# Routing weights of a mixture of experts: one spreading matmul per block, or one per half

**Profile.** The page is one execution under the profiler, slowest core; times in us unless marked ns, Lnnn a source line. Parts: engine busy times, 40 slices in busy tenths (PEclk is TensorE's granted clock), DMA queues, the critical chain, the costliest instruction groups (busy, mean ns, idle before and its releaser), DMA issues. The chain is left out here.

```text
span 148.4 us, 2666 instructions
## 1 busy us (share of the span) xinstructions
PE 117.7 (79%) x910; PEld 84.4 (57%) x910; DVE 108.6 (73%) x276; ACT 79.5 (54%) x138; POOL 66.2 (45%) x64
## 2 busy tenths in 40 slices
PE   0361887949999928994989994999697999999981
PEld 0230453536666615772666773788475788888851
DVE  6679697697898895239589889849998564665562
ACT  5541363676799937880372480866154647363540
POOL 7200443298355990093011381517254754547420
PEclk9999998778999995697799999599999999999998
DMA  3935781655400430000000000000000000020002
GB/s 93 279 108 143 201 219 43 180 138 118 192 2 7 129 98 7 0 0 0 4 2 0 0 0 0 4 0 2 0 0 2 2 0 4 0 71 0 0 0 71
DMA packets 8718, 7.87 MB, mean 53 GB/s; under 512 B 1073, under 2 KB 8113, under 8 KB 8705
## 3 DMA queue, kind: packets, MB, share of 16 engines
q1 hardware_dynamic: 5888, 3.94, 9.7%
q10 hardware_dynamic: 2432, 2.10, 5.2%
q0 software_dynamic: 384, 1.67, 3.8%
HBM read 3.97 MB, written 0.52 MB: 30 GB/s over the span
## 5 line engine op out<-in xcount | busy, mean ns | idle before, releaser
L406 POOL TENSOR_TENSOR hlo<-QS,hhi 128x512 fp32r<-128x512 f32 (+1 forms) x24 | 31.1, 1298 | 41.7 <-ACT hhi L560 41.6
L863 DVE TENSOR_TENSOR KS<-silu,ps 128x512 f32<-128x512 f32 x24 | 16.5, 686 | 13.1 <-ACT silu L550 12.2
L560 ACT ACTIVATE hhi<-QS 128x512 fp32r<-128x512 f32 (+1 forms) x26 | 16.3, 627 | 15.1 <-DVE QS L880 15.1
L991 PE MATMUL ps<-x2hi,w13hi 128*128 128x512 f32 (+1 forms) x52 | 22.4, 430 | 2.3 <-DVE KS L863 2.2
L550 ACT ACTIVATE silu<-ps 128x512 f32<-128x512 f32 (+1 forms) x26 | 15.4, 592 | 13.0 <-PE ps L991 12.9
L991 PE MATMUL ps<-x2lo,w13hi 128*128 128x512 f32 (+1 forms) x52 | 21.0, 404 | 0.0
L991 PE MATMUL ps<-x2hi,w13lo 128*128 128x512 f32 (+1 forms) x52 | 20.9, 402 | 0.0
L747 DVE TENSOR_REDUCE negmax<-ps 128x8 f32<-128x1024 f32 x16 | 18.7, 1211 | 0.0
L507 ACT ACTIVATE PT<-ps 128x1024 f32<-128x1024 f32 x16 | 16.3, 1016 | 2.4 <-PE ps L991 1.9
L880 DVE TENSOR_TENSOR QS<-KS,ps 128x512 f32<-128x512 f32 x24 | 16.2, 680 | 0.6 <-PE ps L991 0.3
L991 PEld LDWEIGHTS ps<-x2hi,w13hi 128*128 128x128 f32 (+1 forms) x52 | 10.1, 194 | 5.7 <-DVE KS L863 4.0
(11 more groups left out here) (147 smaller groups left out, 218.5 us busy)
## 6 DMA issues: line engine op xcount, KB each, us to landing
w_stage<-in_w13T ACTq DMA_DIRECT2D x1, 816.0 KB, 5.2
w_stage<-in_w13T POOLq DMA_DIRECT2D x1, 816.0 KB, 5.1
KS<-kpart SPq DMA_DIRECT2D x6, 128.0 KB, 2.4
QS<-qpart SPq DMA_DIRECT2D x6, 128.0 KB, 2.6
w_stage<-in_w2T POOLq DMA_DIRECT2D x1, 768.0 KB, 5.6
x_sb<-in_x SPq DMA_DIRECT2D x1, 384.0 KB, 6.1
ctx_sb<-in_ctxT SPq DMA_DIRECT2D x1, 384.0 KB, 6.6
KS<-kpart ACTq DMA_DIRECT2D x6, 64.0 KB, 2.1
```

Source lines behind the costliest of these rows:

```text
L406: pool.tensor_tensor(hlo[0:n, s % HBUF, :], hact[0:n, s % HBUF, :], hhi[0:n, s % HBUF, :].bitcast(F32), ALU.subtract).then_inc(hlo_done, 1)
L560: act.activation(hhi[0:n, s % HBUF, :], hact[0:n, s % HBUF, :], ACT.Copy).then_inc(hhi_done, 1)
L863: dve.tensor_tensor(su[:, s % 4, :], silu[:, s % 2, :], ps[:, UB[s % 2], :], ALU.mult).then_inc(u_read, 1)
L991: return pe.matmul(o, lhsT, rhs, start=start, stop=stop)
```

**Old kernel.**

| what | value |
|---|---|
| time before, median of 2 runs | 148.94 us (148.11 to 149.77) |
| the profiled execution's own time | 150.13 us |
| its span in the trace | 148.4 us |
| TensorE busy | 117.7 us (79%), 910 matmuls |
| VectorE busy | 108.6 us (73%) |
| ScalarE busy | 79.5 us (54%) |
| GpSimd busy | 66.2 us (45%) |
| spreading matmuls (`ps<-combT,sel`) | 24, 9.6 us busy |

**Computes.**

```python
combine = zeros((n, E)).at[arange(n)[:, None], tidx].add(tw)   # n = 1024 tokens, E = 16, 4 experts each
g = einsum('nh,eih->nei', x, w1)                               # I = 96 rows of each expert
u = einsum('nh,eih->nei', x, w3)
hact = silu(g) * u * combine[:, :, None]
y = einsum('nei,ehi->nh', hact, w2)
shared = einsum('ni,hi->nh', silu(x @ ws1.T) * (x @ ws3.T), ws2)
return (y + shared).reshape(b, s, h)
```

**Modification.** The rows of the experts are reordered on the host: each of the twelve blocks now holds rows `8j` to `8j + 7` of every one of the 16 experts, in `w1`, `w3` and `w2` alike. A partition then belongs to the same expert in all twelve blocks. `sel` shrinks from 128 x 1536 to 128 x 128, one matmul per half (`weights(0)`, `weights(1)`) replaces twelve, and all products of a half read the same bank.

```diff
+DEALT = 128 // NE
...
-        sel = sb("sel", [128, NE, NI], F32R)
+        sel = sb("sel", [128, NE, DEALT], F32R)
...
-                                         fill=1.0, base=-NE * p, pattern=[[-1, NE], [0, NI]],
+                                         fill=1.0, base=-NE * p, pattern=[[-1, NE], [0, DEALT]],
...
-                    dve.wait_ge(c_done, routed(s))
-                    dve.tensor_tensor(hact[:, s % HBUF, :], su[:, s % 4, :], ps[:, CB[s % 2], :],
+                    dve.wait_ge(c_done, s // NBLK + 1)
+                    dve.tensor_tensor(hact[:, s % HBUF, :], su[:, s % 4, :], bank(CB[s // NBLK]),
                                       ALU.mult).then_inc(h_done, 1)
...
-            def weights(s):
-
-                h, k = divmod(s, NBLK)
-                cols = slice(*rows_of(k))
-                if k:
-                    if k == 1:
-                        pe.wait_ge(combT_ready, h + 1)
-                    if s == 1:
-                        pe.wait_ge(sel_ready, 1)
-                    if s == 1:
-                        pe.wait_ge(x2_done, B)
-                    if s == 2:
-                        pe.wait_ge(oa_ready, B)
-                    if s >= 2:
-                        pe.wait_ge(h_done, s - 1)
-                    matmul(ps[:, CB[s % 2], :], sel[:, :, :].rearrange("p e i -> p (e i)")[:, cols],
-                           combT[h][:, :]).then_inc(c_done, 1)
+            def weights(h):
+
+
+                pe.wait_ge(combT_ready, h + 1)
+                if h == 0:
+                    pe.wait_ge(sel_ready, 1)
+                    pe.wait_ge(oa_ready, B)
+                    pe.wait_ge(x2_done, B)
+                matmul(bank(CB[h]), sel[:, :, :].rearrange("p e i -> p (e i)"),
+                       combT[h][:, :]).then_inc(c_done, 1)
...
             down(0)
-            weights(1)
-            weights(2)
+            weights(0)
...
-                if s <= EARLY + 1:
-
-                    weights(s - 2)
-                elif s < 2 * NBLK:
-                    weights(s - 1)
-                if s == 2 * NBLK - 1:
-                    weights(s)
+                if s == COMBT_AT:
+                    weights(1)
                 if s > EARLY:
                     down(s - DOWN_LAG - (s == EARLY + 1))
                 if s == EARLY + 1:
-                    weights(s - 1)
                     down(s - DOWN_LAG)
...
+    def dealt(w):
+
+
+        return w.reshape(NE, NI // DEALT, DEALT, D).swapaxes(0, 1).reshape(NE * NI, D)
+
     def features_first(w, shared):
 
-        return np.concatenate([np.asarray(w).reshape(NE * NI, D), np.asarray(shared)], 0).T
+        return np.concatenate([dealt(np.asarray(w)), np.asarray(shared)], 0).T
...
-    w2 = np.transpose(np.asarray(L0_ffn_w2), (0, 2, 1)).reshape(NE * NI, D)
+    w2 = dealt(np.transpose(np.asarray(L0_ffn_w2), (0, 2, 1)))
```

**Effect.** Faster: a run takes 3.4% less time than it did.

The changed kernel takes 144.73 us (median of 11 executions, 143.63 to 146.29); the kernel before, measured on the same chip, takes 150.24 us (median of 10, 148.11 to 152.13). The ratio is 0.966, 95% interval 0.960 to 0.971; ratios here compare only the faster executions of both kernels, while the medians take all. The gain is 5.5 us by the medians and about 5.2 us by the ratio, where 2.8 us had been forecast. The profiled execution of the changed kernel took 146.0 us, 144.2 us of it in the trace, against 150.13 and 148.4 us before; so the two traces differ by 4.2 us, less than the medians do.

What follows compares the result with a forecast made beforehand. The prediction took TensorE alone to bound the kernel from 112.6 us to the end of the down products. Its terms, 2.6 + 0.2 + 0.4 - 0.4 = 2.8 us gained, gave 146.1 us, range 145.1 to 147.9 us.

Steps and rivals of the forecast that it cites:

- The step that failed: Before the routing: building the selector on GpSimd, 4 us, lies before anyone needs it, so no gain was counted.
- TensorE alone bounds the tail: From 112.6 us to the end of the down products, the chain of waits is TensorE alone, 73 matmuls in 17.17 us.
- 11 matmuls at 0.235 us leave it: In the tail that TensorE bounds, 11 spreading matmuls go, saving 2.6 us.
- about 0.4 us comes back at the end: After the last up product TensorE waits for VectorE without two spreading matmuls as padding; 0.4 us taken off the gain.
- The 0.2 us between the transposes and the logits: One spreading matmul removed from the chain in the transposes-to-logits stretch, saving 0.2 us.
- the 0.4 us before 92.7 us: Spreading matmuls removed before 92.7 us save 0.4 us, given as an estimate.
- In the second routing VectorE sets the pace: From 98.2 to 112.5 us VectorE is busy 13.24 of 14.30 us and TensorE waits anyway, so removed matmuls save little.
- The rival: TensorE, idle longer while VectorE routes, gets the lower clock over most of the tail; gain cancelled, near 152.0 us; slower 0.04.
- 2.2 us for the tail: In the tail, the 2.6 us from 11 removed matmuls less the 0.4 us given back at the end.
- 0.6 us elsewhere: Outside the tail, 0.2 us between transposes and logits plus 0.4 us before 92.7 us.

Runs made afterwards that it cites:

- run 27: Not a run label: the text says that in the four variants "that were run", 27 matmuls there took 8.3 us.

**Why the gain was 5 us and not 2.8.**

The main cause of the measured outcome was not in the forecast. Shrinking the selector from 128 x 1536 to 128 x 128 shortens two GpSimd selects from 1.58 to 0.40 us, and the old ones had each held up a VectorE operation of 16 or 4 columns on the path to the first routing, for 1.42 and 1.40 us in place of 0.16 and 0.17. TensorE then idled 3.15 us and ran the next stretch at a granted clock of 0.50 (the lower of its two levels, 1.2 GHz), where the changed kernel has 1.00. Putting only the old selects back into the changed kernel brought the stalls back (1.41 and 1.40 us) and took 148.29 us against 144.73 us; with the spreading matmuls all kept and only the selector small, the kernel took 147.05 us against 150.38 us. From the last maxima of the attention to the transposes of the second half's routing weights this is 65.48 us before, 62.10 us after and 65.16 us with the old selects: 3.1 to 3.4 us. The two holds make 2.5 us of it; the rest, 0.6 to 0.9 us, goes with the lower clock, and no run took that apart from the holds.

The step that failed is the sentence that the 4 us of building the selector on GpSimd "lie before anyone needs it" (4.85 us in the trace, from 50.73 to 55.58 us), by which this work was put at nothing. In the traces it cost 3.1 to 3.4 us. The step asked only who waits for the selector, not what GpSimd's work does to the other engines while it runs. The Trainium skill, "SBUF — State Buffer", section "Who interferes with whom", states the rule that fits: VectorE and GpSimd share a pair of SBUF ports, the instruction that takes the pair first keeps it to its end, and an instruction of the other engine that needs it is blocked until then. By that rule casts and `tensor_scalar` operations may collide with any GpSimd instruction (when their operands allow the mode that uses both of VectorE's port pairs), and an operation with two inputs in SBUF only with one that reads. The traces agree on which operations are held: in the kernel before both end with a select, and in the changed kernel with three memsets added on GpSimd a cast was held 2.57 us, while a two-input subtraction was not (0.18 us beside a memset, 1.42 us beside a select). They differ in one thing: the cast was held past the end of the first memset, until the second had ended. That it is ports, and not something else with the same pattern, no run here shows. The stalls stand in the trace of the kernel before: 1.42 us for 128 x 16 elements, where the same operation four microseconds earlier took 0.16 us.

Point by point, the rest:

- That TensorE alone bounds the tail, and that 11 matmuls at 0.235 us leave it (2.6 us), held: from the transposes of the routing weights to the last down product, 29.24 us became 27.16 us, and with the 24 matmuls kept it was 29.26 us.
- That about 0.4 us comes back at the end, because TensorE waits for the last products, held as well, in size: 2.6 us less the 2.08 us that were measured is 0.5 us, and the last seven matmuls took 2.25 us, 0.32 us each in place of 0.235. The 0.4 us was taken without working it out, and VectorE was not alone in it: TensorE's weight loads waited 0.7 us for VectorE's low part (0.5 us in the kernel before) and 0.45 us for GpSimd's (no such wait before).
- The 0.2 us between the transposes and the logits and the 0.4 us before 92.7 us came to nothing: from the last maxima to the routing weights' transposes the kernel took 62.07 us with the 24 matmuls and 62.10 us with two, one trace each. In the second routing VectorE sets the pace, as the forecast had it for that part.
- The rival (TensorE, idle longer while VectorE routes, is granted the lower clock) happened once: 2.0 us of idle, then 0.55 for 3.8 us, where the kernel before kept 1.00. In the changed kernel and in the four variants of it that were run 27 matmuls there took 8.3 us, where at 0.235 us each they would have taken 6.3 us. It cost almost nothing, since VectorE was the limit in that stretch (21.87 us against 22.07 us before, from the transposes of the second half's normalised tokens to those of its routing weights): TensorE caught up and waited for VectorE again. The tail ran at 1.00. The forecast's sum for this case was off as well: 146.1 us and three times 1.7 us are 151.2 us, not 152.0 us. The row in which TensorE waits again:

```profile
110.49 0.19 PEld L992 LDWEIGHTS ps<-x2hi,w13hi 128*128 128x128 f32 x1 [0.39 <-DVE KS L864]
```

Of the terms that the forecast named, 2.2 us for the tail was measured as 2.1 us, 0.6 us elsewhere as none, and the 3.4 us of the selector was missing.

**What to carry to other kernels.**

Work on an engine that nobody waits for is not free if it shares something with an engine that is waited for: watch for what runs beside it, and for operations of a few columns that take over a microsecond. If a tiny VectorE operation ends when a GpSimd instruction ends, shorten the GpSimd instruction or make it wait until VectorE is past its chain: one added wait took a kernel with long selects from 150.62 to 146.02 us, without any less work. Then see what the moved work hits next: in that kernel a later GpSimd instruction held another VectorE operation for 3.22 us. Count what a change removes per engine and per stretch, also for the parts of the change that look like bookkeeping.

**What the runs showed of the hardware.**

- A GpSimd `affine_select` of 128 x 1536 took 1.58 us with an inner run of 96 columns and 2.92 us with an inner run of 8, with three dimensions in its pattern. With 128 x 128, in runs of 8, it took 0.40 us.
- The hold need not be over with one instruction: the cast that began 0.15 us after the first of three memsets on GpSimd, which took 4.04 us together, waited until the second had ended (2.57 us).
- Operations held in the same way are still in the changed kernel: a `tensor_scalar` of 128 x 64 takes 2.23 us at 63.9 us, beside GpSimd's 3.46 us split of the down weights, against 0.20 us for the same operation in the second half. Whether it can be taken away was not tried.
- Three more lengthen the second routing, in the kernel before as after. GpSimd makes low parts there, 1.3 us each. Two steps of the comparison of expert groups, on 128 x 64, take 1.34 and 1.21 us and a product of the same size 1.27 us, against 0.22 us for each of them in the first half. The first two are on the chain of waits of both kernels. VectorE, then GpSimd, of the changed kernel:

```profile
100.21 1.34 DVE L810 TENSOR_TENSOR gcmp<-gtop 128x64 f32<-128x64 f32 x1
101.58 1.21 DVE L811 TENSOR_TENSOR gcmp<-gcmp,tri 128x64 f32<-128x64 f32 x1
...
100.16 1.31 POOL L389 TENSOR_TENSOR x2lo<-x2T,x2hi 128x512 fp32r<-128x512 f32 x1
101.41 1.31 POOL L407 TENSOR_TENSOR hlo<-QS,hhi 128x512 fp32r<-128x512 f32 x1
```

No run moved them.
